# Attention vectors on TensorE, norms on GpSimd, mask ones on VectorE: the start of a graph-attention and mixture-of-experts kernel

## The chip, the cores and the metric

The kernel runs on one core of a Trainium2 chip. The metric is the device time of one execution in microseconds, as the median of several runs.

## What is computed

The input is `x` (1354 tokens, 256 features, float32) and a 0/1 adjacency matrix of 1354 x 1354. Two blocks are added to `x`, each behind a layer norm. The first is graph attention:

```python
h = inp @ W                        # inp = layernorm(x), W is 256 x 256
Wh1 = h @ a[:F_out, :]             # a is 512 x 1
Wh2 = h @ a[F_out:, :]
e = leaky_relu(Wh1 + Wh2.T, 0.2)
attention          =  softmax(where(adj > 0,  e, NEG_INF), axis=1)
negative_attention = -softmax(where(adj > 0, -e, NEG_INF), axis=1)
new = concatenate([attention @ inp, negative_attention @ inp], axis=1) @ wtrans
x = x + elu(new)
```

The second is a feed-forward block on `layernorm(x)`: a shared SwiGLU of width 512, and a routed one whose hidden layer is common to 8 experts, with one group of experts chosen by argmax and two experts of it weighted by a softmax.

Since `h @ a` is `inp @ (W @ a)`, the kernel computes no `h`: it makes the two vectors `W @ a` (256 values each) once, and multiplies the normalised input with them.

## The kernel before

**Tiles.** The tokens stand in T = 11 tiles of 128 for the stages that treat them as columns, and in 11 tiles of R = 124 rows for the main loop over output rows. C = 256, KC = 2 chunks of 128 features. Most matmuls are made of float16 pairs (a high part and a low part, three products). Every engine has one instruction list written out by hand. Semaphores set the order between engines; `link` is a semaphore that an engine raises by an instruction and at once waits for itself.

**The start (about the first 25 us).** SyncE issues `x` in three parts (`X_PARTS`: tiles 0 to 1, 2 to 5, 6 to 9) and the tail (tile 10) in two; then `gat_w` (256 KB), `gat_a` (2 KB, broadcast to all 128 partitions, 256 KB written), weight 0 (`wtrans`), the first adjacency tile, and weights 1 to 5 into the staging buffers. VectorE's `statistics` makes mean and variance of each tile (L850, L851). GpSimd makes the reciprocal root of the variance for each part of `NORM_PARTS` (L513 adds eps, L514 is a power of minus one half). VectorE's `norms` then waits for it and makes a scale (L857) and a bias (L858), standing between the statistics of later tiles. ScalarE's `normalise` (L626) applies them to tiles 0 to 7, GpSimd (L517) to tiles 8 to 10. TensorE transposes each normalised tile (`inp_transpose`, L1233) and issues matmuls without a use in between (`keep_busy`, L1217); ScalarE copies the result out as the high part (`inp_high`, L631) and VectorE makes the low part (`inp_low`, L863).

**The attention vectors.** After five low parts VectorE makes `W @ a` as four multiply-and-sum instructions over 256 columns (L887), scales them by W_SCALE, and splits them into two float16 parts (L889, L890), which raises `wa_ready`. TensorE then computes `t_row` (`st_row`, L1250, 18 matmuls), the per-token columns (`st_cols`, L1241 and L1242), and `s_row`.

**What follows.** ScalarE, after its last `inp_high`, converts weight 0 (L612), makes the first mask (L605, L607: it needs `mask_pad`, raised when the mask's columns hold their ones and pads), and copies `t_row` out (L650). VectorE waits for that copy, takes the maxima per row (L935), makes the columns (L904 to L917) and the shift (L943 to L949, raises `mcol_ready`). GpSimd splits weight 2 (`weight_split`: L531, L533, L535), waits for `mcol_ready`, splits weights 3 and 5, and then makes the low parts of the attention weights (L545). Later VectorE computes the mean token (`mean`, L1156 to L1161) between the scores of the first tile (L962). The main loop over tiles 2 to 10 follows from about 96 us on.

**The masks' ones.** GpSimd fills the two mask buffers `madj` with 1.0 (`mask_rows`, L505, 128 x 1408 bf16): the first ahead of the norms of the last part, the second behind its normalised tiles.

## Time and profile before

| | us |
|---|---|
| median of 3 runs | 355.86 (355.2 to 356.44) |
| the profiled execution, its own time | 355.03 |
| span of the profiled execution | 353.3 |
| around the span (355.03 less 353.3) | 1.7 |
| TensorE matmul busy | 331.4 (94%) |
| VectorE busy | 283.3 (80%) |
| ScalarE busy | 209.3 (59%) |
| GpSimd busy | 148.2 (42%) |
| mean granted TensorE clock | 0.989 of full |

Busy shares are means over the span, in which the first 96 us and the main loop differ: each of the 40 slices of the page is 8.83 us long. The chain that ended last is followed backwards from the last instruction, at each step to what released it.

### The profile page before, as it was taken

What the parts mean: (1) busy time and instruction counts of PE and PEld (TensorE: products, weight loads), DVE (VectorE), ACT (ScalarE), POOL (GpSimd) and SP (SyncE); (2) the same over time, 40 slices, a digit from 0 to 9 for tenths busy, and PEclk for the clock granted to TensorE, in tenths of its full rate; (3) what the DMA queues carried; (4) which work ended last, traced back from release to release, by engine and by line L of the source; (5) the groups of instructions that cost most, each with busy time, mean ns of one, the idle gap of its engine ahead of it and who ended that gap; (6) DMA issues with size and microseconds to landing.
All of it is one profiled execution on the core that took longest, in us unless ns stands there. A gap on an engine that the chain in (4) does not pass through costs nothing.

```text
span 353.3 us, 7643 instructions
## 1 busy us (share of the span) xinstructions
PE 331.4 (94%) x2931; PEld 233.0 (66%) x2932; DVE 283.3 (80%) x741; ACT 209.3 (59%) x394; POOL 148.2 (42%) x137
## 2 busy tenths in 40 slices
PE   7699788777799999999999999999999999999996
PEld 2264446673388588498497597597597597596663
DVE  4997896889979779779789789689689689675464
ACT  3589679779387287287286286386386385361130
POOL 6675653614356056056146145155155164162120
PEclk9999999989899999999999999999999999999999
DMA  7982940432002012012011011021020000000000
GB/s 220 297 255 81 238 117 2 141 98 77 0 16 78 0 22 74 0 24 71 0 36 59 0 49 46 1 62 33 0 73 16 0 16 2 0 19 2 4 12 13
DMA packets 10393, 19.90 MB, mean 56 GB/s; under 512 B 1973, under 2 KB 7333, under 8 KB 10357
## 3 DMA queue, kind: packets, MB, share of 16 engines
q1 hardware_dynamic: 10356, 19.41, 19.5%
q8 instruction: 23, 0.38, 0.5%
q14 instruction: 14, 0.11, 0.1%
HBM read 18.01 MB, written 1.39 MB: 55 GB/s over the span
## 4 chain that ended last, share of the span: by engine, by line
PE 75%; DVE 12%; ACT 6%; issue 3%; DMA 2%; POOL 1%; SPq 0%; DVEq 0%
PE psum L1348 15%; PE psum L1384 10%; PE psum L1385 10%; PE psum L1388 10%; PE psum L1312 6%; PE psum L1307 6%; PE psum L1308 6%; PE psum L1295 3%; DVE ew L838 2%; PE psum L1250 1%; ACT ramp L662 1%; DMA xall<-x 1%; PE psum L1366 1%; PE psum L1365 1%; PE psum L1369 1%
## 5 line engine op out<-in xcount | busy, mean ns | idle before, releaser
L545 POOL TENSOR_TENSOR work<-work 128x992 f16<-128x992 f32 (+3 forms) x33 | 72.6, 2201 | 45.8 <-ACT work L672 45.2
L1385 PE MATMUL psum<-ew,h_hi 128*128 128x512 f16 x164 | 62.1, 379 | 0.0
L1384 PE MATMUL psum<-ew,h_hi 128*128 128x512 f16 x164 | 62.1, 379 | 0.0
L1348 PE MATMUL psum<-flat_hi,in_hi 128*128 128x124 f16 (+1 forms) x352 | 59.5, 220 | 2.2 <-DVE gl L1006 2.2
L1348 PE MATMUL psum<-flat_hi,in_lo 128*128 128x124 f16 (+1 forms) x352 | 59.6, 220 | 0.0
L1348 PE MATMUL psum<-flat_lo,in_hi 128*128 128x124 f16 (+1 forms) x352 | 59.5, 220 | 0.0
L1307 PE MATMUL psum<-v_hi,work 128*128 128x257 f16 x242 | 54.8, 273 | 0.0
L1308 PE MATMUL psum<-v_lo,work 128*128 128x256 f16 x242 | 54.8, 273 | 0.0
L554 POOL TENSOR_TENSOR h_lo<-hid,h_hi 128x496 f16<-128x496 f32 (+1 forms) x22 | 30.7, 1395 | 36.5 <-ACT h_hi L701 36.5
L667 ACT ACTIVATE work<-work 128x992 f32<-128x992 f32 (+3 forms) x33 | 31.4, 951 | 21.8 <-DVE work L962 21.8
L1078 DVE SCALAR_TENSOR_TENSOR acc_o<-psum,comb,acc_o 128x256 f32<-128x256 f32 x43 | 20.8, 484 | 28.8 <-PE psum L1388 28.4
L1388 PE MATMUL psum<-ew,h_lo 128*128 128x512 f16 x164 | 42.1, 379 | 0.0
L962 DVE TENSOR_TENSOR work<-psum,ramp 128x496 f32<-128x496 f32 (+3 forms) x66 | 38.1, 618 | 4.4 <-PE psum L1295 4.0
L688 ACT ACTIVATE flat<-psum,lnsb 128x128 f32<-128x128 f32 x22 | 8.9, 453 | 50.9 <-PE psum L1320 50.9
L1348 PEld LDWEIGHTS psum<-flat_hi,in_hi 128*128 128x128 f16 x352 | 35.8, 102 | 2.5 <-issue 2.3
L662 ACT ACTIVATE ramp<-s_row,t_ramp 128x124 f32<-128x124 f32 (+1 forms) x121 | 36.3, 384 | 0.0
L935 DVE CUSTOM_DVE_ANT_0 ttr_out<-madj,t_row 128x1354 bf16<-128x1354 bf16 x22 | 35.9, 1630 | 0.0
L1348 PEld LDWEIGHTS psum<-flat_lo,in_hi 128*128 128x128 f16 x352 | 35.0, 99 | 0.2
L1348 PEld LDWEIGHTS psum<-flat_hi,in_lo 128*128 128x128 f16 x352 | 35.0, 99 | 0.0
L1312 PE MATMUL psum<-v_hi,work 128*128 128x257 f16 x242 | 32.1, 272 | 0.6 <-POOL work L545 0.6
L672 ACT ACTIVATE work<-work 128x992 f16<-128x992 f32 (+3 forms) x33 | 31.6, 956 | 1.0
L1388 PEld LDWEIGHTS psum<-ew,h_lo 128*128 128x128 f16 x164 | 16.0, 98 | 19.3
(196 smaller groups left out, 667.7 us busy)
## 6 DMA issues: line engine op xcount, KB each, us to landing
adj_sb<-adj SPq DMA_DIRECT2D x11, 592.4 KB
stage<-ex_out SPq DMA_DIRECT2D x8, 512.0 KB, 4.8
...
stage<-sh_in SPq DMA_DIRECT2D x2, 512.0 KB, 10.7
...
```

What stands on the lines that cost most here:

```text
L545: nc.gpsimd.tensor_tensor(scored(p_lo[:, u], t, u), scored(prob[:, u % 2], t, u), scored(p_hi[:, u], t, u), ALU.subtract).then_inc(plo_don ...
L662: nc.scalar.activation(ramp[:, j, 0:r], s_row[:, i], ACT.Relu, bias=t_ramp[:, j:j + 1], scale=1.0 - SLOPE).then_inc(ramp_ready, 1)
L672: nc.scalar.activation(scored(p_hi[:, u], t, u), scored(prob[:, u % 2], t, u), ACT.Copy).then_inc(phi_done, 1)
L935: prep.link(nc.vector.tensor_tensor_reduce(out=ttr_out[:, :], in0=madj[t % 2][:, 0:N], in1=t_row[:, 0:N], scale=1.0, scalar=-2 * BIG, op0= ...
L962: nc.vector.tensor_tensor(o3, q3, ramp[:, j0:j0 + n, 0:rows(t)], ALU.subtract if s else ALU.add).then_inc(z_done, 1)
L1307: mm(acc_ps[s][:, 0:VW], lhsT=p_hi[:, u, s, i], rhs=v_hi[:, j0 + j, s, 0:VW], start=(j0 + j == 0), stop=False)
L1308: mm(acc_ps[s][:, 0:C], lhsT=p_hi[:, u, s, i], rhs=v_lo[:, j0 + j, s, :], start=False, stop=False)
L1312: ins = mm(acc_ps[s][:, 0:VW], lhsT=p_lo[:, u, s, j * P:(j + 1) * P], rhs=v_hi[:, j0 + j, s, 0:VW], start=False, stop=(j0 + j == T - 1))
L1348: ins = mm(bank[:, c * P:c * P + rows(t)], lhsT=a[:, w, k, cols], rhs=b[:, k, 0:rows(t)], start=(n == 0), stop=(n == len(terms) - 1))
L1384: mm(bank, lhsT=h_hi[:, 1, k, :], rhs=ew[:, 0, k, cols], start=(k == 0), stop=False)
L1385: mm(bank, lhsT=h_hi[:, 1, k, :], rhs=ew[:, 1, k, cols], start=False, stop=False)
L1388: ins = mm(bank, lhsT=h_lo[:, 1, k, :], rhs=ew[:, 0, k, cols], start=False, stop=(k == KH - 1))
```

## The change

- The attention vectors are made on TensorE: four `matmul` calls in float32 (`attention_vectors`; a float32 matmul call is recorded as two instructions, so eight), with W transposed on the host as the stationary operand and `a` as a moving operand of two columns, into four columns of PSUM bank 1. They stand behind the transposes of tile 5 and four instead of eight `keep_busy` matmuls. VectorE scales and splits the result from PSUM in two instructions, in place of four multiply-and-sums, a cast and a subtraction. `gat_a` is loaded in a layout of 4 values per partition, 2 KB in all, in place of the broadcast.
- GpSimd makes the scale and the bias of the norms itself (a multiplication of the mean by -1, the variance scaled and moved, the power, and a product of two operands); VectorE's `norms` is gone. `NORM_PARTS` has five parts in place of four, the last with three tiles.
- The ones and pads of both masks are written by VectorE behind its first memsets, and so ahead of the statistics, as 704 float32 words per partition, each of them two bf16 ones.

```diff
-    NORM_PARTS = [(0, 2), (2, 4), (4, 6), (6, T)]
+    NORM_PARTS = [(0, 2), (2, 4), (4, 6), (6, 8), (8, T)]
...
-        ga_sb = early(2 * C).rearrange("p (k c) -> p k c", c=C)
-        wa_out = early(C)
+        ga_sb = sb("ga_sb", [P, KC, 2])
...
+        wa_ps = psum[:, 1, 4 * T:4 * T + 2 * KC].rearrange("p (k c) -> p k c", c=2)
...
-            sp.dma_start(ga_sb[:, :, :], gat_a.partition_broadcast(P)).then_inc(gat_in, 16)
+            sp.dma_start(ga_sb[:, :, :], gat_a).then_inc(gat_in, 16)
...
-            def mask_rows(m):
-                link(nc.gpsimd.memset(m[:, :], 1.0))
-                nc.gpsimd.memset(m[0:R, N:N + 1], -FAR)
-                nc.gpsimd.memset(m[0:R, N + 1:NP], -BIG).then_inc(mask_pad, 1)
-
             for a, b in NORM_PARTS:
-                if b == T:
-                    mask_rows(madj[0])
                 pool.wait_ge(stats0, b)
-                link(nc.gpsimd.tensor_scalar(rs0[:, a:b], mv0[:, a:b, 1], EPS, None, ALU.add))
-                nc.gpsimd.tensor_tensor(rs0[:, a:b], rs0[:, a:b], neg_half[:, a:b], ALU.pow).then_inc(rstd0, 1)
+                nc.gpsimd.tensor_scalar(norm0[:, 1, a:b], mv0[:, a:b, 0], -1.0, None, ALU.mult)
+                link(nc.gpsimd.tensor_scalar(rs0[:, a:b], mv0[:, a:b, 1], X_SCALE ** -2, EPS * X_SCALE ** -2, ALU.mult, ALU.add))
+                link(nc.gpsimd.tensor_tensor(norm0[:, 0, a:b], rs0[:, a:b], neg_half[:, a:b], ALU.pow))
+                nc.gpsimd.tensor_tensor(norm0[:, 1, a:b], norm0[:, 1, a:b], norm0[:, 0, a:b], ALU.mult).then_inc(normed0, b - a)
             for t in range(BY_ACT_ROWS, T):
                 pool.wait_ge(normed0, t + 1)
                 nc.gpsimd.tensor_scalar(inp[:, t, :], xall[:, t, :], norm0[:, 0, t:t + 1], norm0[:, 1, t:t + 1],
                                         ALU.mult, ALU.add).then_inc(inp_scaled, 1)
-            mask_rows(madj[1])
...
             nc.vector.memset(mcol[:, :, :], 0.0).then_inc(zeros, 1)
+            for m in madj:
+                link(nc.vector.memset(m[:, :].bitcast(F32), BF16_ONES))
+                nc.vector.memset(m[0:R, N:N + 1], -FAR)
+                nc.vector.memset(m[0:R, N + 1:NP], -BIG).then_inc(mask_pad, 1)
...
-            def norms(part):
-
-                a, b = NORM_PARTS[part]
-                dve.wait_ge(rstd0, part + 1)
-                link(nc.vector.tensor_scalar(norm0[:, 0, a:b], rs0[:, a:b], X_SCALE, None, ALU.mult))
-                nc.vector.scalar_tensor_tensor(out=norm0[:, 1, a:b], in0=mv0[:, a:b, 0], scalar=-1.0, in1=norm0[:, 0, a:b],
-                                               op0=ALU.mult, op1=ALU.mult).then_inc(normed0, b - a)
...
             dve.wait_ge(x_in[1], 16)
-            statistics(2, 3)
-            norms(0)
-            statistics(3, 5)
-            norms(1)
-            statistics(5, 6)
+            statistics(2, 6)
             dve.wait_ge(x_in[2], 16)
-            statistics(6, 8)
-            norms(2)
-            statistics(8, T - 1)
+            statistics(6, T - 1)
             dve.wait_ge(x_in[3], 32)
             statistics(T - 1, T)
             for t in range(5):
                 inp_low(t)
-            norms(3)
-
-            dve.wait_ge(gat_in, 32)
-            for k in range(KC):
-                for s in range(2):
-                    link(nc.vector.tensor_tensor_reduce(out=wa_out[:, :], in0=gw_sb[:, k, :], in1=ga_sb[:, s, :], scale=W_SCALE,
-                                                        scalar=0.0, op0=ALU.mult, op1=ALU.add, accum_out=wa[:, k, s:s + 1]))
-            link(nc.vector.tensor_copy(wa_parts[:, 0, :, :], wa[:, :, :]))
-            nc.vector.tensor_tensor(wa_parts[:, 1, :, :], wa[:, :, :], wa_parts[:, 0, :, :], ALU.subtract).then_inc(wa_ready, 1)
+
+            dve.wait_ge(wa_mm, 1)
+            link(nc.vector.tensor_scalar(wa_parts[:, 0, :, :], wa_ps, W_SCALE, None, ALU.mult))
+            nc.vector.scalar_tensor_tensor(out=wa_parts[:, 1, :, :], in0=wa_ps, scalar=W_SCALE, in1=wa_parts[:, 0, :, :],
+                                           op0=ALU.mult, op1=ALU.subtract).then_inc(wa_ready, 1)
...
+            def attention_vectors():
+
+                pe.wait_ge(gat_in, 32)
+                for k in range(KC):
+                    for c in range(KC):
+                        ins = mm(wa_ps[:, k, :], lhsT=gw_sb[:, c, k * P:(k + 1) * P], rhs=ga_sb[:, c, :], start=(c == 0), stop=(c == KC - 1))
+                ins.then_inc(wa_mm, 1)
+
             for t in range(TR):
                 inp_transpose(t)
-                keep_busy((0, 3, 1, 1, 1, 8)[t])
+                keep_busy((0, 3, 1, 1, 1, 4)[t])
+            attention_vectors()
```

## Rows read from the trace of the kernel before

**Rows 1.** The page's slices: busy tenths of TensorE.

```profile
PE   7699788777799999999999999999999999999996
```

**Rows 2.** Chain that ended last, in order of time: start us, us, what.

```profile
1.29 4.38 DMA xall<-x
```

**Rows 3.** Timeline, VectorE and GpSimd, first 18 us: start, us, engine, line, operation.

```profile
1.45 0.27 DVE L844 MEMSET bias_rows<- 128x256 f32 x1
...
5.70 0.43 DVE L850 BATCH_NORM_STATS2 bn<-xall 128x6 f32<-128x256 f32 x1 [1.08 <-DMA xall<-x]
...
7.32 0.22 POOL L513 TENSOR_SCALAR rs<-mv 128x2 f32<-128x2 f32 x1 [1.55 <-DVE mv L851]
...
7.62 0.72 POOL L514 TENSOR_TENSOR rs<-rs,neg_half 128x2 f32<-128x2 f32 x1
...
10.42 1.27 POOL L505 MEMSET madj<- 128x1408 bf16 x1
...
10.50 1.22 DVE L857 TENSOR_SCALAR norm<-rs 128x2 f32<-128x2 f32 x1
...
14.01 1.19 POOL L514 TENSOR_TENSOR rs<-rs,neg_half 128x5 f32<-128x5 f32 x1
...
15.79 2.06 POOL L517 TENSOR_SCALAR work<-xall,norm 128x256 f32<-128x256 f32 x3 [0.58 <-DVE norm L858]
```

**Rows 4.** DMA from issue to landing: x, and weights 1 and 2.

```profile
DMA to landing us min/median/max: 2.6/4.4/5.8
```

```profile
6.20 1.96 SPq L401 DMA_DIRECT2D stage<-sh_in  x2
...
DMA to landing us min/median/max: 10.6/10.7/10.8
```

**Rows 5.** Timeline: the attention vectors on VectorE.

```profile
18.16 0.92 DVE L889 CAST wa_parts<-wa 128x4 f16<-128x4 f32 x1
...
19.12 0.16 DVE L890 TENSOR_TENSOR wa_parts<-wa,wa_parts 128x4 f16<-128x4 f32 x1
```

**Rows 6.** TensorE: timeline rows, and float32 matmuls in the chain (start, us, what).

```profile
13.71 1.89 PE L1217 MATMUL psum<-fill 128*128 128x512 bf16 x8
...
18.48 0.38 PE L1233 MATMUL psum<-ident_f,work 128*128 128x128 f32 x2
...
19.34 0.39 PE L1250 MATMUL psum<-inp_hi,wa_parts 128*128 128x512 f16 x1 [0.26 <-DVE wa_parts L890]
```

```profile
99.28 0.35 PE psum L1326 x4
```

**Rows 7.** Timeline, ScalarE: the last high part and the copy of t_row.

```profile
18.90 0.38 ACT L631 ACTIVATE inp_hi<-psum 128x256 f16<-128x256 f32 x1
...
23.11 1.30 ACT L650 ACTIVATE t_row<-psum 128x1354 f32<-128x1354 f32 x1 [0.21 <-PE psum L1250]
```

**Rows 8.** Timeline, VectorE and GpSimd, 21 to 44 us.

```profile
21.65 2.98 POOL L535 TENSOR_TENSOR in_lo<-stage,in_hi 128x1024 f16<-128x1024 f32 x1
...
24.60 1.57 DVE L935 CUSTOM_DVE_ANT_0 ttr_out<-madj,t_row 128x1354 bf16<-128x1354 bf16 x1
...
36.24 1.26 DVE L962 TENSOR_TENSOR work<-psum,ramp 128x496 f32<-128x496 f32 x2 [2.62 <-PE psum L1295]
...
37.41 1.65 DVE L1156 TENSOR_TENSOR row_mean<-row_sum 128x2 f32<-128x2 f32 x1
...
39.75 2.07 POOL L545 TENSOR_TENSOR work<-work 128x992 f16<-128x992 f32 x1 [0.70 <-ACT work L672]
...
40.20 3.05 DVE L935 CUSTOM_DVE_ANT_0 ttr_out<-madj,t_row 128x1354 bf16<-128x1354 bf16 x1
```

**Rows 9.** Windows: us, busy (count) PE, PEld, DVE, ACT, POOL, then clock, DMA, GB/s.

```profile
11.00:12.00 1.00, 0.00 (x0) 0.00 (x0) 0.90 (x3) 0.00 (x0) 0.87 (x3) 1.00 1.05 230
```

```profile
30.00:32.00 2.00, 2.00 (x19) 1.02 (x17) 1.91 (x5) 2.00 (x6) 1.61 (x2) 1.00 0.00 0
...
90.00:92.00 2.00, 2.00 (x5) 0.71 (x6) 1.89 (x6) 0.40 (x2) 1.81 (x1) 0.50 0.00 0
```

8 lines of the change are left out of this document (4 added, 4 removed).

## The prediction

> **What bounds the kernel now.** I read the slices of the page first: TensorE is at nine tenths or more in nearly every slice from the twelfth on, and mostly lower before it, so there are two stages: a start of some 96 us with gaps, and a main loop that is TensorE's [rows 1]. The diff touches only the first 25 us. So the question is how much earlier the start's engines get to the loop; nothing in the loop changes. Then the chain that ended last: in the first 20 us it runs from the landing of x's second part (1.29 + 4.38 = 5.67) over VectorE's statistics and norms to the attention vectors, and then to TensorE [rows 2]. Then the timeline of each engine, with two questions per row: what did it wait for, and how long was it itself. Two rows show a stall inside the instruction: L857, two values per partition, took 1.22 us beside GpSimd's mask memset (10.42 + 1.27 = 11.69; L857 ended at 11.72), and L889, four values, 0.92 beside the second such memset, where L890 of the same size took 0.16 [rows 3, 5].
>
> **Statistics.** After the change VectorE has nothing between the statistics. The masks come first: 704 words against 0.27 us for 256 give 0.74 us each, some 1.8 us with the pads and the links for both, so VectorE is free at 3.8, where the first part of x lands at 0.8 + 2.6 = 3.4 [rows 4]. The statistics of tiles 0 and 1 then end at 5.0, still ahead of 5.70, at which the second part lands [rows 3]; cost nothing, and 0.7 us more would still be hidden by that wait. The third part of x landed at about 1.8 + 5.8 = 7.6 [rows 4]. A tile's statistics step takes 0.54 (an estimate: L850's 0.43 and 0.1 of links and aggregate), so tiles 2 to 10 run from 5.70 to 10.6. GpSimd, which waited for statistics at L513 [rows 3], doesn't wait any more after its second part.
>
> **GpSimd's chain becomes the pace.** A part now takes: multiplication 0.2, affine step 0.23, power 0.72 for two tiles, product, with some 0.08 between linked ones (7.54 to 7.62) [rows 3]. The product of two operands of two values has no row: it lies between L513's 0.22 (nearly no work per value) and L514's 0.72 (the power). I take 0.2, since L514's price grows by (1.19 - 0.72) / 3 = 0.16 per value, which is work of the power and not of an operand. That makes 1.5 us per part. Tile 3's statistics end at 6.9, so part two is done at 8.45, the next at 9.95 and 11.45, and the last, with three tiles, at 13.1. Before, L517, which waited for the last, began at 15.79. GpSimd's three tiles take 2.06, as before [rows 3]: 15.25 against 17.85. The second memset of ones is behind them no more, the first is no more between the parts.
> A rule of the Trainium skill speaks against this move: "GPSIMD Engine Reference", section "Engine selection", wants elementwise work on VectorE, since GpSimd is about twice as slow with two inputs. By it the five products would cost twice VectorE's 0.16, some 0.16 us more per part than on VectorE; the rows agree with neither side yet, as no short product is in them.
>
> **Attention vectors.** Removed from VectorE: four L887, a cast of 0.92 and a subtraction that ended at 19.28 [rows 5], for which TensorE waited [rows 6]. Added on TensorE: eight float32 instructions. Above, two float32 transposes of the same size take 0.38, which is 1.5 for eight; below, the four L1326 of the gate, with as few columns, advance the chain by 0.35, which is 0.7, and I take this nearer row [rows 6]. They start when four idle matmuls are through: tile 5 is transposed at 11.45, the fill before took 1.89 for eight [rows 6], so 12.6, and the result is there at 13.4. VectorE's two short instructions, as L890 [rows 5], give `wa_ready` at 13.8, or 14.6 by the upper bound. Neither ends last: TensorE needs it only behind the transposes of tile 10. Those start at 15.3 (GpSimd's last tile), a transposed tile (0.38) with its fill before the next matmul some 0.45, so `st_row` starts at 15.75 against 19.34 [rows 6]: 3.6 us earlier. Queued behind the new matmuls on TensorE are the transposes of tile 6, ready at 12.2 and then done at 13.75; tiles 7 to 9 follow at their own readiness, so the delay is gone before tile 10. The load of `gat_a` writes 2 KB in place of 256 KB, which takes about 1.1 us out of the DMA queue for all that is behind it (at 230 GB/s, as from 11 to 12 us [rows 9]).
>
> **What is late next.** ScalarE's last high part starts at 15.75 in place of 18.90; the weight and the mask behind it take as long as before, and it reaches `t_row` at 19.8 against 23.11 [rows 7]: 3.3 us. TensorE's path (columns, `s_row`, the values) is 3.5 earlier. Then three engines meet. Weight 2 landed at 7.2 + 10.8 = 18.0 [rows 4] and is the one thing here that follows the clock on the wall rather than the chain: with the shorter queue it lands at 17. GpSimd's three steps on it end at 21.3 if nothing stops them, and at 22.5 if VectorE's weight step gets in first. Before, L535 ended at 24.63, just as L935 began at 24.60 [rows 8]. Now L935 wants to begin at 21.3. What happens when they overlap is in the rows: L935 at 40.20 took 3.05 in place of 1.57, ending 1.5 after GpSimd's 39.75 + 2.07 = 41.82; and L1156, of two values, took 1.65 and ended at 39.06, just when GpSimd's instruction before L545 did (39.75 - 0.70 = 39.05) [rows 8]. So L935 waits 0 to 1.2 us; I take 1.0. This itself is hidden: VectorE later stands idle 2.62 us for TensorE ahead of L962 [rows 8]. But `mcol_ready`, and with it GpSimd's next two weights, come 2.3 instead of 3.3 us earlier, their last step ends at 36.75, and the mean's four short instructions wait for that. Behind them L935 waits for L545 as before. The sum at the end of that L935 is 40.4 against 43.25: 2.85 us earlier; without the collision 3.3.
> The Trainium skill, "SBUF — State Buffer", section "Who interferes with whom", says that VectorE with two SBUF inputs and a reading GpSimd instruction exclude each other for a whole instruction, the first one winning. By that rule, the rows of L935 and L1156 agree, and VectorE's new memsets and the statistics stay clear of GpSimd.
>
> **From there on** everything follows from the chain: the DMA engines moved nothing from 30 to 32 us [rows 9], so no load is late that could hold the rest at its old place, and the loads after it are issued when buffers come free. The loop takes what it took. I take 2.9 us. The profiled execution is 355.03 (span 353.3 and 1.7 around it), so it would be 352.1. The median of the runs shown is 0.8 above the profiled one, so the median becomes 355.86 - 2.9 = 353.0.
>
> **Rivals.**
> - *GpSimd's product is dear.* If it costs as much as the power (0.72), a part takes 2.05, the last is done at 15.3 and the gain shrinks by 2.2 to 0.7: 355.2, and a price halfway gives 354.1. For: L514 is the only two-operand row that short. Against: its growth per value. Chance 0.12.
> - *The gain is lost ahead of the loop.* In 40 to 96 us VectorE and GpSimd exclude each other many times; one turned pair costs up to 2.1 us (one L535 or L545) and could eat 2 us of the 2.9: 354.9 to 355.9. Against: past 43 us all of them hang on one chain and move together. Chance 0.10; the reverse, a pair that turns in favour (350.7 to 351.6), 0.07.
> - *Slower: the clock falls in the start.* Fewer idle matmuls, and the granted clock does fall to 0.50 after a lull at 90 to 92 us [rows 9]. The place would be 15.7 to 30 us, where TensorE's 18 matmuls, the columns and the values are the chain. At 1.2 instead of 2.4 GHz, a stretch of 2 us as the one shown does 1 us of work less; from 6 us at the low clock on the sign turns, and 8 us of the 14 give 355.86 - 2.9 + 4 = 357.0. Against: TensorE did nothing at all from 11 to 12 us and kept its full clock [rows 9], and the new order has no lull as long, since the parts come 1.5 us apart. The Trainium skill, "TensorE: Matmul & The Clock Gate", section "What's actually happening", takes a throttled clock as the default that activity lifts, which names the danger. Chance 0.05.
> - *My forecast*, 2.0 to 3.9 us less: 351.9 to 353.9. Chance 0.66.
>
> **How the numbers follow.** Faster by over 0.3% (1.07 us, about what a measurement of this kernel can tell from no change): the forecast, the favourable turn, half of the dear product and little of the second rival: 0.66 + 0.07 + 0.06 + 0.03 = 0.82. Same: 0.13. Slower: 0.05. The range reaches from 351.4, a turned pair in favour, to 354.9, into the dear product and the lost gain; what is left out holds some 0.2.
>
> **What would show it.** Right: no VectorE row of a few values above 0.3 us before 20 us; statistics done by 10.7; GpSimd's parts 1.5 us apart; `st_row` first at 15.7, `t_row` at 19.8, L935 lengthened by about 1 us, scores behind the second L935 at 40.5 and the first instructions of the loop some 2.9 us earlier, with the loop's own length unchanged. Wrong: GpSimd's product above 0.4; `st_row` held by `wa_ready`; a clock under 1.00 before 30 us; or a start that is 3.5 us earlier at 20 us and not at 96.

## The result, and the profile after

| | before | after |
|---|---|---|
| median, us | 355.53 (355.12 to 356.44, 4 runs) | 351.46 (350.21 to 356.55, 4 runs) |
| time after / time before | | 0.988 (95% interval 0.9858 to 0.9901) |
| profiled execution, its span | 353.3 | 349.6 |
| VectorE / GpSimd busy, us | 283.3 / 148.2 | 282.1 / 147.4 |

The kernel became faster, by 1.2%, more than the 0.8% I had forecast. The run of 356.55 is over 1.5% above the fastest and counts as slow, so it is left out of the ratio, and as it has no trace its cause isn't known; the other three lie at 350.2, 351.3 and 351.6, and the middle one is just under the range's low end of 351.4. The same kernel run again in a later series had a median of 352.26, inside the range, and a ratio of 0.9919 (0.989 to 0.9948). So what I got wrong is small, and it has to be found in the trace: its span is 3.7 us shorter, where I forecast 2.9.

The slices of the page after the change, TensorE and its granted clock. Against [rows 1] four of the first six slices are fuller, three of the eighth to eleventh are emptier, and the last 29 are the same. The clock's fifth slice (35 to 44 us) isn't full, which comes up below:

```profile
PE   8998898676699999999999999999999999999996
PEclk9999899999999999999999999999999999999999
```

The chain that ended last (start us, us, what). Before, it began with x's landing [rows 2]; now it runs over VectorE's memsets, GpSimd's parts, and TensorE:

```profile
2.98 0.66 DVE madj L841
...
4.97 0.23 POOL norm L506
...
11.72 0.86 PE psum L1197 x4
12.58 0.79 PE psum L1238 x8
...
15.74 0.43 PE psum L1230 x2
```

The timeline of VectorE and GpSimd in the first 16 us (start us, us, engine, line, operation); it answers to [rows 3] and [rows 5]:

```profile
2.98 0.65 DVE L841 MEMSET madj<- 128x704 f32 x1
...
3.73 0.41 DVE L848 BATCH_NORM_STATS2 bn<-xall 128x6 f32<-128x256 f32 x1
...
10.15 1.81 DVE L853 TENSOR_TENSOR inp_lo<-psum,inp_hi 128x256 f16<-128x256 f32 x5
13.40 0.16 DVE L868 TENSOR_SCALAR wa_parts<-psum 128x4 f16<-128x4 f32 x1 [1.45 <-PE psum L1238]
```

```profile
4.97 0.23 POOL L506 TENSOR_SCALAR norm<-mv 128x2 f32<-128x2 f32 x1 [0.64 <-DVE mv L849]
...
6.42 0.19 POOL L509 TENSOR_TENSOR norm<-norm 128x2 f32<-128x2 f32 x1
6.63 0.22 POOL L506 TENSOR_SCALAR norm<-mv 128x2 f32<-128x2 f32 x1
...
11.96 0.87 POOL L508 TENSOR_TENSOR norm<-rs,neg_half 128x3 f32<-128x3 f32 x1
...
13.39 1.64 POOL L512 TENSOR_SCALAR work<-xall,norm 128x256 f32<-128x256 f32 x3 [0.23 <-POOL norm L509]
```

The two VectorE stalls of [rows 3, 5] are gone, the statistics are done where the first low part begins (10.15), and GpSimd goes from part to part without a wait. TensorE and ScalarE, in answer to [rows 6] and [rows 7]:

```profile
12.42 0.95 PE L1238 MATMUL psum<-ga_sb,work 128*128 128x2 f32 x8
...
15.58 0.38 PE L1230 MATMUL psum<-inp_hi,wa_parts 128*128 128x512 f16 x1
```

```profile
15.56 0.38 ACT L625 ACTIVATE inp_hi<-psum 128x256 f16<-128x256 f32 x1 [0.15 <-PE psum L1213]
...
19.48 1.28 ACT L644 ACTIVATE t_row<-psum 128x1354 f32<-128x1354 f32 x1
```

SyncE's issues of weights 1 and 2, with the time to landing of these and weight 3, in answer to [rows 4]. Weight 2 was issued at 6.4 and landed 9.3 later, at 15.7, where before it landed at 18.0:

```profile
L401 SPq DMA_DIRECT2D stage<-sh_in x2: 352/396/440, 6.0 to 6.4; - x2
...
DMA to landing us min/median/max: 8.4/9.3/10.1
```

GpSimd and VectorE from 15 to 40 us, in answer to [rows 8]:

```profile
15.76 1.05 POOL L525 TENSOR_SCALAR in_hi<-stage 128x1024 f16<-128x1024 f32 x1 [0.73 <-DMA stage<-sh_in]
...
18.03 2.99 POOL L529 TENSOR_TENSOR in_lo<-stage,in_hi 128x1024 f16<-128x1024 f32 x1
...
33.27 2.13 POOL L529 TENSOR_TENSOR so_lo<-stage,so_hi 128x1024 f16<-128x1024 f32 x1
35.98 2.07 POOL L539 TENSOR_TENSOR work<-work 128x992 f16<-128x992 f32 x1 [0.59 <-ACT work L666]
```

```profile
20.95 1.57 DVE L915 CUSTOM_DVE_ANT_0 ttr_out<-madj,t_row 128x1354 bf16<-128x1354 bf16 x1
...
33.64 1.77 DVE L1136 TENSOR_TENSOR row_mean<-row_sum 128x2 f32<-128x2 f32 x1
...
36.54 2.94 DVE L915 CUSTOM_DVE_ANT_0 ttr_out<-madj,t_row 128x1354 bf16<-128x1354 bf16 x1
...
39.53 1.26 DVE L942 TENSOR_TENSOR work<-psum,ramp 128x496 f32<-128x496 f32 x2
```

L915 at 20.95 took 1.57 us, its bare length: GpSimd's L529 ended at 18.03 + 2.99 = 21.02, and the two passed each other by less than 0.1 us. This is the meeting for which I had put 1.0 us. The later two are there as before: L1136 ends (35.41) when GpSimd's L529 does (35.40), and L915 at 36.54 waits for L539.

Behind the mean the kernel after has a fall of TensorE's clock that the kernel before doesn't have at this place. TensorE stood idle for 2.2 us and then ran at the lower level (columns as in [rows 9]):

```profile
38.00:40.00 2.00, 2.00 (x8) 0.97 (x7) 1.97 (x3) 0.00 (x0) 0.06 (x1) 0.50 1.07 250
```

It cost nothing here, since scores(0,1), the scores behind the second L915 (at 39.53), waited for VectorE anyway: they are 3.76 us earlier than before, and the first scores, at 32.47 against 36.24, are 3.77 earlier.

### The profile page after: what moved, and what is told of

Its sections match the earlier page's. It is cut to its first block, busy times and chain, and to the rows that moved or that the text cites. A ratio compares the mean times of both kernels' runs of the same rounds, so it can differ in the third digit from the quotient of the medians.

```text
span 349.6 us, 7649 instructions
## 1 busy us (share of the span) xinstructions
PE 329.6 (94%) x2936; PEld 232.4 (66%) x2936; DVE 282.1 (81%) x731; ACT 209.3 (60%) x394; POOL 147.4 (42%) x143
## 4 chain that ended last, share of the span: by engine, by line
PE 77%; DVE 10%; ACT 7%; issue 3%; POOL 1%; DMA 1%; SPq 0%; DVEq 0%; POOLq 0%
PE psum L1337 15%; PE psum L1377 10%; PE psum L1374 10%; PE psum L1373 10%; PE psum L1301 6%; PE psum L1297 6%; PE psum L1296 6%; PE psum L1284 3%; DVE ew L832 2%; PE psum L1230 1%; ACT ramp L656 1%; PE psum L1354 1%; PE psum L1358 1%; PE psum L1355 1%; DVE work L942 1%
## 5 line engine op out<-in xcount | busy, mean ns | idle before, releaser
L539 POOL TENSOR_TENSOR work<-work 128x992 f16<-128x992 f32 (+3 forms) x33 | 72.6, 2201 | 45.3 <-ACT work L666 44.8
L1337 PE MATMUL psum<-flat_hi,in_hi 128*128 128x124 f16 (+1 forms) x352 | 57.9, 217 | 2.1 <-DVE gl L986 2.1
L1337 PE MATMUL psum<-flat_hi,in_lo 128*128 128x124 f16 (+1 forms) x352 | 58.0, 217 | 0.0
L1337 PE MATMUL psum<-flat_lo,in_hi 128*128 128x124 f16 (+1 forms) x352 | 57.9, 217 | 0.0
L915 DVE CUSTOM_DVE_ANT_0 ttr_out<-madj,t_row 128x1354 bf16<-128x1354 bf16 x22 | 35.8, 1625 | 0.0
## 6 DMA issues: line engine op xcount, KB each, us to landing
stage<-ex_in SPq DMA_DIRECT2D x2, 512.0 KB, 10.6
```

What stands on the lines that cost most here:

```text
L539: nc.gpsimd.tensor_tensor(scored(p_lo[:, u], t, u), scored(prob[:, u % 2], t, u), scored(p_hi[:, u], t, u), ALU.subtract).then_inc(plo_don ...
L915: prep.link(nc.vector.tensor_tensor_reduce(out=ttr_out[:, :], in0=madj[t % 2][:, 0:N], in1=t_row[:, 0:N], scale=1.0, scalar=-2 * BIG, op0= ...
L1337: ins = mm(bank[:, c * P:c * P + rows(t)], lhsT=a[:, w, k, cols], rhs=b[:, k, 0:rows(t)], start=(n == 0), stop=(n == len(terms) - 1))
```

## The experiments

All kernels in one table. The columns are starts in us: GpSimd's three normalised tiles; ScalarE's copy of `t_row`; GpSimd's split of weight 2 (to its end); VectorE's first maximum of maxima (and how long it took); the mean (start to end); the scores behind the second maximum, `scores(0,1)`; the eighth scores, with which the loop begins; then the span, the median and the ratio to before with its interval.

| kernel | tiles | t_row | weight 2 | maximum | mean | scores(0,1) | loop | span | median | ratio |
|---|---|---|---|---|---|---|---|---|---|---|
| before | 15.79 | 23.11 | 19.38–24.63 | 24.60 (1.57) | 37.41–39.68 | 43.29 | 99.89 | 353.3 | 355.53 | 1 |
| after | 13.39 | 19.48 | 15.76–21.02 | 20.95 (1.57) | 33.64–36.02 | 39.53 | 96.13 | 349.6 | 351.46 | 0.988 (0.9858–0.9901) |
| after_again | 13.38 | 19.47 | 15.61–20.86 | 20.94 (1.57) | 33.62–36.02 | 39.51 | 97.64 | 351.0 | 352.26 | 0.9919 (0.989–0.9948) |
| u_masks | 15.10 | 21.18 | 18.15–23.38 | 22.65 (2.16) | 35.34–39.77 | 41.90 | 101.95 | 355.3 | 354.89 | 0.9971 (0.9936–1.0007) |
| u_norms | 14.54 | 21.57 | 16.37–20.77 | 23.45 (1.57) | 35.74–40.17 | 42.29 | 102.58 | 356.0 | 357.5 | 1.0018 (0.9977–1.0059) |
| u_vec | 13.47 | 19.54 | 18.55–22.94 | 21.00 (3.36) | 35.41–37.86 | 41.27 | 99.45 | 352.9 | 354.64 | 0.9984 (0.9954–1.0014) |
| dma256 | 13.24 | 19.32 | 18.99–24.57 | 20.79 (1.79) | 33.47–34.95 | 38.41 | 95.11 | 348.6 | 350.72 | 0.9899 (0.9843–0.9954) |
| prod_twice | 14.54 | 20.62 | 16.15–21.40 | 22.09 (1.57) | 34.79–37.18 | 40.67 | 97.30 | 350.7 | 352.5 | 0.9941 (0.9922–0.996) |
| mean_free | 13.47 | 19.63 | 15.27–20.51 | 21.10 (1.57) | 33.78–34.35 | 37.02 | 95.09 | 348.5 | 348.9 | 0.9836 (0.981–0.9861) |
| before_mean | 15.48 | 22.81 | 19.07–24.32 | 24.28 (1.57) | 37.12–37.67 | 40.19 | 96.91 | 350.3 | 353.46 | 0.996 (0.9935–0.9986) |
| masks_mean | 14.60 | 20.68 | 17.65–22.90 | 22.15 (2.17) | 36.53–37.09 | 39.21 | 95.94 | 349.4 | 350.81 | 0.989 (0.9864–0.9917) |
| norms_mean | 14.52 | 21.55 | 16.23–20.63 | 23.43 (1.57) | 35.71–36.27 | 39.35 | 96.06 | 349.5 | 351.58 | 0.9929 (0.9904–0.9955) |
| vec_mean | 13.45 | 19.56 | 18.54–22.93 | 21.02 (3.33) | 33.73–34.29 | 36.49 | 96.97 | 351.9 | 353.48 | 0.9948 (0.9921–0.9975) |
| split_late2 | 13.41 | 19.48 | 17.67–22.41 | 20.95 (2.88) | 33.65–38.76 | 40.88 | 100.84 | 354.3 | 355.98 (one run) | |
| split_late_mean | 13.29 | 19.36 | 17.00–22.30 | 20.83 (2.89) | 35.21–35.77 | 38.06 | 96.23 | 349.6 | 351.54 | 0.9892 (0.9854–0.9929) |
| best1 | 12.71 | 20.81 | 16.34–21.58 | 22.28 (1.57) | 34.98–35.54 | 38.20 | 96.52 | 349.9 | 351.6 | 0.9908 (0.9876–0.9941) |
| merge_mean | 12.59 | 19.39 | 15.85–21.20 | 20.87 (1.75) | 33.56–34.12 | 36.97 | 95.09 | 348.5 | 350.36 | 0.9866 (0.9837–0.9895) |

The span less the loop's start is 253.3 to 253.5 in all of these but vec_mean (254.9): the loop is untouched, and what differs happens before it.

The way from scores(0,1) to the loop, though, isn't always the same. It takes 56.6 to 56.7 us in before, after, dma256, prod_twice, before_mean, masks_mean and norms_mean, and 58.1 to 58.3 in after_again, u_vec, mean_free, split_late_mean, best1 and merge_mean. These six have a fall of the granted clock (to 0.50 or 0.57) 52 to 56 us behind scores(0,1), just ahead of the loop; I call it the late fall. Five of the first group have one too (before, dma256, prod_twice, before_mean, norms_mean), but 47 to 51 us behind scores(0,1). In u_masks, u_norms, split_late2 and vec_mean it takes 60.0 to 60.5. As after and after_again are one kernel, 1.5 us of any difference in the columns loop and span can be this alone.

**The change run again (after_again).**

> The changed kernel itself, unedited, run again as the base for the others of this set. The first profile showed 351.3 us with the mean token done at 36.02 and the scores behind it at 39.53. In four kernels that differ little the time went from 350 to 359 us, so I expect more than one time for this one too: most runs near 350.2 to 351.6, some 354 to 356.

VectorE's rows are those of the first run within 0.05 us, and weight 2 is split 0.15 us earlier, until TensorE takes up its work behind a lull at 92.1 us; then the eighth scores start at 97.64 in place of 96.13. The windows (us; busy and count of PE, PEld, DVE, ACT, POOL; clock, DMA, GB/s), first of after_again, then of after:

```profile
90.00:92.00 2.00, 0.00 (x0) 0.00 (x0) 1.89 (x8) 0.00 (x0) 0.56 (x1) 0.93 0.00 0
92.00:94.00 2.00, 1.89 (x6) 1.01 (x7) 1.97 (x5) 1.13 (x3) 0.00 (x0) 0.50 0.00 0
```

```profile
90.00:92.00 2.00, 0.00 (x0) 0.00 (x0) 1.89 (x8) 0.00 (x0) 0.57 (x1) 1.00 0.00 0
92.00:94.00 2.00, 1.93 (x10) 1.04 (x11) 1.96 (x5) 1.23 (x3) 0.12 (x1) 1.00 0.00 0
```

TensorE is idle from 90 to 92 us in both. Behind that lull the granted clock was at its lower level (0.50, 1.2 GHz) in one execution and at full in the other, and that is 1.5 us. The kernel before has the lower level from 90 to 92 us [rows 9], but behind an earlier lull (busy 0.33 of 2 us from 88 to 90), and there it cost nothing: 56.60 us from scores(0,1) to the loop, as in after. Executions of one kernel can stand in groups 1.3 to 1.7 us apart (before_mean: four at 352.0 to 352.3, four at 353.4 to 353.6, two above 355), and medians of one kernel differ by up to 0.8 us (after 351.46 and 352.26, before from 354.84 to 355.53). The traces separate part of what the medians blur.

**Undoing one part each (u_masks, u_norms, u_vec).**

```diff
--- u_masks: the masks back on GpSimd, at their old places
+                if b == T:
+                    mask_rows(madj[0])
...
+            mask_rows(madj[1])
...
-            for m in madj:
-                link(nc.vector.memset(m[:, :].bitcast(F32), BF16_ONES))
--- u_norms: VectorE's norms and the four NORM_PARTS back
-                nc.gpsimd.tensor_scalar(norm0[:, 1, a:b], mv0[:, a:b, 0], -1.0, None, ALU.mult)
...
+            norms(0)
--- u_vec: the vectors on VectorE, the broadcast load, eight fills
-            attention_vectors()
...
+            sp.dma_start(ga_sb[:, :, :], gat_a.partition_broadcast(P)).then_inc(gat_in, 16)
```

> The changed kernel, with the masks' ones back on GpSimd at their old places (the first ahead of the norms of the last part, the second behind the three tiles). My theory: GpSimd's chain is the pace of the first 15 us, and in the changed kernel the last part's multiplication begins at 11.38. The fill of 1.27 us and its pads and link (1.4 in all) push it to 12.8, so the last float32 transposes go from 15.09 to some 16.5 and the copy of t_row from 19.48 to 20.9: 1.4 us of the gain are lost, some 352.7 on a profiled time of 351.3. The second fill delays the split of weight 2 as well, from 15.76 to about 18.2, so it ends near 23.5 and L915 (ready at 22.4) may wait up to 1 us for it: up to 353.7. Rival: the fills only hurt by the VectorE instruction of the norms that stood still beside them (1.05 us of L857), which is gone in the changed kernel, so that putting them back costs nothing.

> The changed kernel, with the norms as before: GpSimd makes the power, VectorE the scale and the bias between the statistics, four parts. Masks and attention vectors stay as changed. My theory: the last part is applied from about 14.6 on (before 15.67, less the 1.05 us in which L857 stood still beside the fill), so GpSimd's three tiles end at 16.7 in place of 15.03, the copy of t_row comes 1.6 to 1.8 us later than 19.48 and the kernel takes 352.9 to 353.1 beside a profiled 351.3. Rival: the chain over GpSimd (1.59 us per part) and the one over VectorE are about equally long once the fills are away, and the difference is under 0.5 us.

> The changed kernel, with the attention vectors as before: four multiply-and-sums on VectorE behind five low parts, eight idle matmuls, W as it is and a broadcast to all partitions (256 KB written). My theory: the vectors are ready at about 15.0 in place of 13.76, TensorE wants them at 15.4 to 15.6, so the computation itself costs 0 to 0.3 us. What costs is the 256 KB: weight 2 lands 1 to 2.3 us later than 15.7, GpSimd's step L529 then ends at 22 to 23.3 in place of 21.02, and L915, ready at 20.95, stands still 1 to 2.3 us beside it; the rest of the start follows by the same amount: 352.3 to 353.6 beside 351.3. Rival: the work that left VectorE (3.6 us of it) is the main gain of the change, and undoing it costs 2 us or more with L915 at its normal 1.57 us.

Each undone part alone brings the median back to that of before, within the intervals, and further than I had expected (352.7 to 353.7, 353, and 352.3 to 353.6). The executions spread, though: three of the ten of u_masks took 351.8 to 351.9, no more than some of after's, and its profiled one was the longest, 357.07. Three parts that are each worth the whole gain can't add up, so the trace has to say what each undoes. In u_masks `t_row` is 1.7 us later, in u_norms 2.1, in u_vec 0.06. The rest arises behind. First the mean, two values at a time, from the timeline of VectorE in u_masks:

```profile
35.73 1.99 DVE L1143 CAST inp_hi<-row_mean 128x2 f16<-128x2 f32 x1
37.75 2.02 DVE L1145 TENSOR_TENSOR inp_lo<-row_mean,inp_hi 128x2 f16<-128x2 f32 x1
```

Then, in the windows of u_masks (columns as above), the clock, and TensorE's busy time and counts:

```profile
38.00:40.00 2.00, 0.00 (x0) 0.00 (x0) 2.00 (x2) 1.44 (x5) 1.75 (x1) 0.52 1.12 159
40.00:42.00 2.00, 1.57 (x4) 0.59 (x5) 1.97 (x5) 0.00 (x0) 0.00 (x0) 0.50 1.08 287
42.00:44.00 2.00, 2.00 (x8) 1.05 (x7) 2.00 (x4) 0.81 (x1) 0.00 (x0) 0.50 1.02 252
```

The mean took 4.4 us in u_masks and u_norms, 2.4 in the kernel after: the same four instructions, met by two GpSimd steps instead of one (L1143 ended when GpSimd's step of 35.56 + 2.13 did, L1145 with that of 37.69 + 2.07). TensorE stood idle for it, and its granted clock fell to 0.50 and stayed there to 44 us. Scores(0,1) of u_masks is 2.4 us later than in after, and 4.3 us are lost at the scores that after has at 50.59 (54.88 here), so another 1.9 are lost behind the low clock. The loop is 5.8 later, but the last 1.5 of it is the late fall that after_again shows too. In u_norms the same three figures are 2.8, 4.8 and 6.5; in u_vec 1.7, 1.8 and 3.3, so the middle fall cost nothing there. This clock fall is the rival that I gave 0.05, at another place (38 us, not 16 to 30) and with a longer idle time of TensorE in front of it (4.3 us, against 2.2 in after), which is the mean's, not that of fewer idle matmuls.

**The load alone (dma256).** The kernel after, with the old 256 KB load back beside the new 2 KB one:

```diff
+            sp.dma_start(spare_row[:, :], gat_a.rearrange("p k s -> (p k s)").partition_broadcast(P)).then_inc(dummy_in, 16)
```

> The changed kernel, with one more load: the 512 values of a written to all 128 partitions (256 KB) into a spare tile, just behind gat_a, as the kernel before had it. Nothing waits for it but the end. My theory: weight 2 lands 1 to 2.3 us later (17 to 18.0 in place of 15.7), L529 ends at 22 to 23.3 and L915 takes 2.6 to 3.9 us in place of 1.57; time 352.3 to 353.6 beside a profiled 351.3, all of it from the collision. Rival: the load is hidden, since no engine waits for a DMA at that place (time within 0.3 us).

`t_row` didn't move (19.32), weight 2's split began at 18.99 in place of 15.76, and the time was 350.7, not longer than after's, where I had expected 352.3 to 353.6. The steps of GpSimd, and VectorE's maximum, in dma256:

```profile
20.12 1.04 POOL L531 TENSOR_SCALAR stage<-stage 128x1024 f32<-128x1024 f32 x1
21.25 3.32 POOL L533 TENSOR_TENSOR in_lo<-stage,in_hi 128x1024 f16<-128x1024 f32 x1
```

```profile
20.79 1.79 DVE L919 CUSTOM_DVE_ANT_0 ttr_out<-madj,t_row 128x1354 bf16<-128x1354 bf16 x1
```

and the same two in u_vec:

```profile
20.81 2.13 POOL L529 TENSOR_TENSOR in_lo<-stage,in_hi 128x1024 f16<-128x1024 f32 x1
```

```profile
21.00 3.36 DVE L918 CUSTOM_DVE_ANT_0 ttr_out<-madj,t_row 128x1354 bf16<-128x1354 bf16 x1
```

In dma256 the maximum arrived during GpSimd's middle step and got in between it and the last, which then took 3.32 in place of 2.13. In u_vec it arrived 0.19 us after the last step had begun, and waited it out. So the 256 KB load isn't costly in itself; it puts weight 2 in another phase to `t_row`, and in which of GpSimd's steps the maximum arrives decides who waits.

**The mean without the lock (mean_free).** By the lock I mean that one of the two engines stands still for the rest of the other's instruction, as in the rows above. The sum goes to PSUM, and the two instructions behind it take their one wide operand from there:

```diff
-                link(nc.vector.tensor_tensor(row_mean[:, :], row_sum[:, 0, :], row_sum[:, 1, :], ALU.add))
-                nc.vector.tensor_scalar(row_mean[:, :], row_mean[:, :], 1.0 / N, None, ALU.mult).then_inc(row_mean_done, 1)
+                nc.vector.tensor_reduce(mean_ps, row_sum[:, :, :].rearrange("p h k -> p k h"), AX_X, ALU.add).then_inc(row_mean_done, 1)
...
-                nc.vector.tensor_copy(inp_hi[:, :, N], row_mean[:, :]).then_inc(row_mean_done, 1)
+                nc.vector.tensor_scalar(inp_hi[:, :, N], mean_ps, 1.0 / N, None, ALU.mult).then_inc(row_mean_done, 1)
```

> The changed kernel, with the four short instructions of the mean token made so that none has two operands in SBUF or is a plain copy or scale from SBUF to SBUF: a reduction into PSUM, and two instructions that read PSUM. My theory: between 33 and 40 us VectorE's short instructions stand still beside GpSimd's weight steps, for 2.4 us in the changed kernel (L1136 took 1.70) and for 4.4 in the one with the fills on GpSimd. Without it the mean is done at about 34.4 in place of 36.02, the second L915 begins at 35.4 ahead of GpSimd's L539, takes 1.57, and the scores (0, 1) start at 37.0 in place of 39.5; TensorE doesn't idle around 35 us and keeps its clock. Time 348.5 to 350 against 351.3, and less spread. Rival: the wait only moves to the second L915, which ends with L539 at 38.0 as before, and the scores stay at 38 to 39.5; time within 1 us.

Timeline of VectorE in mean_free:

```profile
33.78 0.15 DVE L1137 TENSOR_REDUCE psum<-row_sum 128x2 f32<-128x4 f32 x1
33.98 0.17 DVE L1139 TENSOR_SCALAR inp_hi<-psum 128x2 f16<-128x2 f32 x1
34.18 0.17 DVE L1141 SCALAR_TENSOR_TENSOR inp_lo<-psum,inp_hi 128x2 f16<-128x2 f32 x1
```

All three ran while GpSimd's 2.13 us step (from 33.42) was under way, and none waited. Scores(0,1) came 2.5 us earlier, at 37.02, the clock was full from 36 to 42 us, and at 348.9 us this is faster than both kernels, with a smaller spread (348.7 to 350.2). Its profiled execution had the late fall, so its span is only 1.1 us shorter than that of after, and 2.5 shorter than that of after_again, which had it too. The Trainium skill, "SBUF — State Buffer", section "Who interferes with whom", says that a VectorE instruction with at most one SBUF input, outside its two-port modes, doesn't contend with GpSimd, and that `tensor_reduce` never does; these three rows agree.

**The same mean in the other kernels (before_mean, masks_mean, norms_mean, vec_mean).** With the mean's edit in each, what a part is worth can be read with that lock out of the way.

> The kernel before the change, with nothing changed but the lock-free mean. My theory: there too the mean and the maximum behind it lost 2.6 us beside GpSimd: the scores (0, 1) come at 40.7 in place of 43.29 and the time falls from 354.9 to about 352.3. The change and the lock-free mean then add up: 352.3 - 3.4 = 348.9. Rival: the lock only cost in the changed kernel, as its engines meet at another phase (time above 354).

> The kernel with the masks' ones back on GpSimd, with the same lock-free mean. That kernel had t_row 1.7 us later than the changed one, but scores (0, 1) 2.4 later, scores (1, 0) 4.3 later and a span 5.7 longer in its profile. My theory: what it lost beyond 1.4 to 1.7 us came from the mean (4.4 us for four short instructions, each one waiting out one GpSimd step), and from TensorE's clock, which fell in the lull that this made. With the lock-free mean the mean takes 0.8 us, the clock holds, and the time is 1.4 to 1.7 us above that of the changed kernel with the lock-free mean. Rival: the extra loss has another cause, and this kernel stays 3 us or more above it.

> The changed kernel with the lock-free mean, and with the norms back as before (GpSimd the power, VectorE scale and bias). With the ordinary mean this showed t_row at 21.57 in place of 19.48 and a span of 356.0 in place of 349.6, most of it behind 35 us. My theory: the norms on GpSimd are worth the shift of t_row, 2.0 us, and no more; with the lock-free mean the time is 350.7 to 351.1 beside 348.9. Rival: they are worth 3 us or more even so.

> The changed kernel with the lock-free mean, and with the attention vectors back on VectorE (with the broadcast load of 256 KB). With the ordinary mean t_row stayed at 19.54, but L918, the first maximum, took 3.36 us since GpSimd's last step on weight 2 began 0.2 us ahead of it. My theory: the computation on VectorE costs nothing, and the load costs between 0 and 2 us, by the side on which that step falls: 349 to 350.8 beside 348.9, with more spread than it. Rival: the vectors on TensorE are worth more than 2 us by themselves.

Against mean_free (348.9, scores(0,1) at 37.02): the masks on VectorE are worth 1.9 us by the median and 2.2 at scores(0,1) (350.81; 39.21), the norms on GpSimd 2.7 and 2.3 (351.58; 39.35), and the lower group of its runs, at 351.2, shows 2.3 too. For vec_mean my expectation of the time failed: scores(0,1) came at 36.49, even 0.5 earlier, but the median is 353.48. Here are GpSimd's rows and a window (columns as above) of vec_mean:

```profile
35.11 3.32 POOL L530 TENSOR_TENSOR so_lo<-stage,so_hi 128x1024 f16<-128x1024 f32 x1
38.39 5.42 POOL L540 TENSOR_TENSOR work<-work 128x992 f16<-128x992 f32 x2
```

```profile
42.00:44.00 2.00, 2.00 (x6) 0.76 (x5) 1.97 (x6) 0.00 (x0) 1.82 (x1) 0.50 0.99 226
```

The first maximum met GpSimd's last step on weight 2 (3.33 in place of 1.57), so the next weights came 1.7 us later; their last step was held up itself, and L540 began at 38.39 in place of 36.14. TensorE waited 2.4 us for it (to 40.52) and then ran at the lower clock, and the scores that mean_free has at 48.19 come at 51.42: 3.2 us later. The spans differ by 3.4 (351.9 against 348.5), but not from this alone: 1.9 are left at the loop's start, as mean_free has the late fall and vec_mean doesn't, and 1.5 arise in the loop, in that execution alone. So making the vectors on TensorE doesn't shorten the way to `t_row` (19.56 against 19.63), and what the traces show it to be worth comes from weight 2's phase. By the medians it is worth the most of the three, 4.6 us; no run has the vectors on VectorE without the 256 KB load, so the two aren't fully separated. Before_mean shows that the old kernel had the same wait at the mean: scores(0,1) 3.1 us earlier (0.3 of it is there at `t_row` already), but the median, 353.46, only 1.4 under the 354.84 of before in the same series, where I had expected 352.3.

**GpSimd's part, one product longer (prod_twice).**

```diff
+                link(nc.gpsimd.tensor_tensor(rs0[:, a:b], norm0[:, 1, a:b], norm0[:, 0, a:b], ALU.mult))
```

> The changed kernel, with GpSimd's product of each part issued twice, the first time into a buffer that nothing reads, with a link behind it. My theory: each part takes 0.28 to 0.30 longer, GpSimd never waits for statistics from its first part on, so the last part is 1.4 to 1.5 later, at 14.6, and the copy of t_row 1.4 later at 20.9. The time follows only if no order between VectorE and GpSimd turns: 352.7 or, with the mean caught by more GpSimd steps, up to 356. Rival: GpSimd's chain has slack against ScalarE's tiles (0.77 us each) and the copy of t_row moves by under 0.7.

Five parts later GpSimd's tiles start 1.15 us later, `t_row` 1.14, scores(0,1) 1.14, the span 1.1: what is added to GpSimd's chain reaches the end in full. That is 0.23 a part, where I had expected 0.28 to 0.30; the median, 352.5, is 1.0 above the first of after and 0.2 above the second. Each added product took 0.20:

```profile
6.31 0.19 POOL L509 TENSOR_TENSOR rs<-norm 128x2 f32<-128x2 f32 x1
6.65 0.20 POOL L510 TENSOR_TENSOR norm<-norm 128x2 f32<-128x2 f32 x1
```

**The disputed meeting, forced (split_late, split_late2, split_late_mean).** A spare memset ahead of the split of weight 2 delays it, so that VectorE's first maximum falls into GpSimd's last step:

```diff
+            pool.wait_ge(staged[2], 16)
+            nc.gpsimd.memset(spare_ones[:, :], 1.0)
```

> The changed kernel, with a memset of 1408 bf16 ones into a spare tile ahead of GpSimd's split of weight 2, behind the wait for that weight. It rebuilds what the prediction had assumed: a last step on weight 2 that runs while the first maximum L915 wants to start. VectorE's L832 (ready at 16.9) now goes first, GpSimd's three steps start at about 18.0, 19.1 and 20.3, and L915, ready at 20.95, waits for the last one's end at 22.4. My theory: L915 takes 2.9 to 3.0 in place of 1.57, mcol and GpSimd's weights 3 and 5 come 1.4 later, the mean is done at 37.4 and the time is 352.4 to 353 beside 351.5. Rival: the slack behind L915 (2.6 us of VectorE waiting ahead of the scores) takes it up and nothing moves.

> The kernel after with one addition: ahead of the split of weight 2 GpSimd sets 1408 bfloat16 values per partition of a spare tile (its wait for the weight comes first), so that the split of weight 2 stands later by that one instruction and VectorE's first maximum of maxima (1.57 us alone) falls into one of the three GpSimd steps of 2.1, 1.1 and 3.0 us. Theory of the prediction (the first maximum waits out the GpSimd step it meets): the maximum takes 3.2 to 4.6 us in place of 1.57, its end moves from 22.52 to between 24.0 and 25.5 us, the gather of the maxima from 26.4 to about 28 to 29.5, and scores(0,1) from 39.53 to about 41 to 42.5. Rival (VectorE gets in between two GpSimd steps, as in the run with an additional 256 KB load): the maximum stays under 2 us, and scores(0,1) moves only by what the weights' lateness moves GpSimd, under 0.7 us.

> The same addition (GpSimd sets 1408 bfloat16 values of a spare tile ahead of the split of weight 2) with the row mean free of the lock (its sum in PSUM), to be set against the run that has the mean's change alone: scores(0,1) at 37.02 us, 348.9 us. Theory of the prediction: the first maximum meets a GpSimd step and waits it out, and that is all that is lost: scores(0,1) 1.5 to 3 us later, at 38.5 to 40, and the time 1.5 to 3 us longer, 350.4 to 352. Rival one (VectorE gets in between two steps): scores(0,1) within 0.7 us of 37.02 and the time within 1 us of 348.9. Rival two (the wait sets off a fall of TensorE's granted clock): scores(0,1) as in the theory, but the eighth scores later by 2 us or more beyond that, and a time of 352.5 or above.

The median of split_late is 355.37 (ratio 0.9973, 0.994 to 1.0005), where I had expected 352.4 to 353, and three of its ten took 350.6 to 353.0. Its profiled execution took 569 us at a mean granted clock of 0.559, and isn't read here; split_late2 is the same kernel, run once more. Its rows, and windows behind:

```profile
20.28 2.13 POOL L530 TENSOR_TENSOR in_lo<-stage,in_hi 128x1024 f16<-128x1024 f32 x1
```

```profile
20.95 2.88 DVE L918 CUSTOM_DVE_ANT_0 ttr_out<-madj,t_row 128x1354 bf16<-128x1354 bf16 x1
...
34.74 1.99 DVE L1142 CAST inp_hi<-row_mean 128x2 f16<-128x2 f32 x1
```

```profile
38.00:40.00 2.00, 0.59 (x2) 0.28 (x3) 2.00 (x4) 0.00 (x0) 0.73 (x1) 0.50 1.05 319
40.00:42.00 2.00, 2.00 (x7) 0.67 (x5) 1.97 (x4) 0.00 (x0) 0.00 (x0) 0.50 0.99 256
```

With everything until 20.95 as in after, the maximum now takes 2.88 in place of 1.57: 1.3 us, a little less than the 1.6 that the theory gave at least. The first scores hide it, as I had said (32.47 in both; in the pair without the mean's lock they don't, 34.04 against 32.61). But the gather of the maxima, and GpSimd's next weights, end 1.3 later (36.70 against 35.40), the mean meets two more steps (to 38.76 against 36.02), scores(0,1) is 1.35 later, and TensorE's low clock behind the mean (idle for 5.0 us, then at 0.50 to 42 us) makes it 3.2 at the scores that after has at 50.59 (53.79 here). The loop starts 4.7 us later; the last 1.5 come with a late fall (0.74 and 0.50 from 94 to 98 us), which after_again has without any meeting. By the median of split_late the whole gain is gone. In split_late_mean, without the mean's lock, the same 1.32 us leave 1.04 at scores(0,1) (38.06 against 37.02) and 1.1 in the span, 349.6 against 348.5; the median is 2.6 us longer, with runs from 350.0 to 353.7. The third rival of that run, a clock fall behind the wait, didn't take place in its trace.

**Two versions on top (best1, merge_mean).** best1 has the mean's edit, the attention vectors behind tile 3, and for the last part no bias: GpSimd's tiles as (x - mean) * scale. merge_mean has the first two, and tiles 4 to 7 as one part:

```diff
--- best1
-                nc.gpsimd.tensor_scalar(inp[:, t, :], xall[:, t, :], norm0[:, 0, t:t + 1], norm0[:, 1, t:t + 1],
-                                        ALU.mult, ALU.add).then_inc(inp_scaled, 1)
+                nc.gpsimd.tensor_scalar(inp[:, t, :], xall[:, t, :], mv0[:, t, 0:1], norm0[:, 0, t:t + 1],
+                                        ALU.subtract, ALU.mult).then_inc(inp_scaled, 1)
--- merge_mean
-    NORM_PARTS = [(0, 2), (2, 4), (4, 6), (6, 8), (8, T)]
+    NORM_PARTS = [(0, 2), (2, 4), (4, 8), (8, T)]
```

> A version meant to be faster than both: the changed kernel with the lock-free mean, with the three last tiles normalised on GpSimd as (x - mean) * scale, so that the last part needs no negated mean and no product, and with the attention vectors placed behind the transposes of tile 3, where TensorE waits anyway. GpSimd's three tiles then begin at 12.8 in place of 13.4, the transposes of tiles 6 to 9 are not held up by the vectors, and t_row should be copied 0.6 to 0.9 earlier, at 18.6 to 18.9. The maximum L915 then comes at 20.1 to 20.4 and meets GpSimd's last step on weight 2, which may take 0 to 0.6 of it. Time 348.0 to 348.9 beside 348.9. Rival: all of it is lost to that meeting (349 or more).

> The changed kernel with the lock-free mean, with four parts of norms (0 to 1, 2 to 3, 4 to 7, 8 to 10), and the attention vectors behind the transposes of tile 3. Each part costs GpSimd 0.7 us of fixed steps beyond the power, so the last part is done at about 12.2 in place of 13.16; ScalarE's tiles 4 to 7 start 0.5 later and end at 13.4, and the last transposes come at 14.6 in place of 15.1. The copy of t_row is at 19.0; time 348.3 to 348.9 beside 348.9 of the lock-free mean alone. Rival: the phase against GpSimd's steps on weight 2 turns and L915 loses up to 1 us: 349 to 350.

Both miss. In best1 the tiles start 0.76 us earlier than in mean_free, and then take more than twice as long:

```profile
12.71 3.65 POOL L519 TENSOR_SCALAR work<-xall,mv,norm 128x256 f32<-128x256 f32 x3
```

In merge_mean they start 0.9 earlier and take what they took, and `t_row` still starts at 19.39, 0.24 earlier: TensorE's own queue of transposes and fills ends last then, its last transposes beginning at 15.06, against 15.29 in mean_free, though GpSimd was through at 14.24. In after, GpSimd's last tile ended at 15.03, and TensorE's queue alone would have come to it at about 14.95 (an estimate: the transposes of tile 6 at 13.23 and four steps of 0.43). So shortening one alone gives little, while lengthening one costs in full (prod_twice). Neither beats mean_free.

## Why the prediction was right or wrong

| step | predicted | measured |
|---|---|---|
| statistics done | 10.6 | 10.2 |
| one GpSimd part / its product | 1.5 / 0.2 | 1.59 / 0.19 |
| parts done | 8.45, 9.95, 11.45, 13.1 | 8.25, 9.84, 11.41, 13.16 |
| attention vectors ready | 13.8 | 13.8 |
| `st_row` | 15.75 | 15.58 |
| last high part / `t_row` | 15.75 / 19.8 | 15.56 / 19.48 |
| weight 2 landed | 17 | 15.7 |
| L935's wait beside GpSimd | 1.0 | 0 |
| end of the second L935 | 40.4 (2.85 earlier) | 39.48 (3.77 earlier) |
| span | 2.9 less | 3.7 less |

**The step that failed** is the term "L935 waits 0 to 1.2 us; I take 1.0", which took the 3.3 us at `t_row` down to 2.85 at the end of the second L935. The mechanism is real: where the meeting takes place VectorE waits out GpSimd's step (u_vec, vec_mean, split_late2). But it didn't take place here, since weight 2 landed 2.3 us earlier and not 1.0, at 15.7. The time is that of the rival "a pair that turns in favour (350.7 to 351.6)", to which I had given 0.07, though I had looked for such pairs from 40 to 96 us, and this one stands at 21. I had taken only the bytes of the shorter queue. SyncE's issues shrank too: the two of weights 1 and 2 stand at 0.83 us in all, where [rows 4] show 1.96, so that weight 2 was issued 0.8 us earlier, and landed after 9.3 us and not 10.8. GpSimd was done at 21.02, not at 22.5. That is 0.45 us of the 0.9 by which the sum was short. Another 0.33 lies in front of it: the last high part 0.19 earlier than I had it, since GpSimd's three tiles took 1.64 and not the 2.06 of [rows 3], and `t_row` 0.13 closer behind it. The rest, 0.1, is GpSimd's L539 starting 0.1 sooner behind its weights. The forecast of the time, 353.0, missed by more than the sum did, by 1.5: I had put the median 0.8 above the profiled execution, and in the first series it stood 0.2 above it (351.46 against 351.3), in the second 0.5 below.

**The price of that step was wrong as well, in the other direction.** I counted the meeting at 0.45 us at the end. Forced, it costs 1.35 at scores(0,1), since it moves the mean into two further GpSimd steps, and 3.2 behind the low clock of TensorE that followed; of the 4.7 at the loop, 1.5 is the late fall. With the split of weight 2 begun at 17.00, 17.67 or 18.55 the two met, with 15.76 or 18.99 they didn't: by the medians of after and split_late, 3 to 4 us hang on when one split begins. "Gain lost ahead of the loop" at 0.10, described as one turned pair of up to 2.1 us, was the right rival at the wrong place (the pairs that turned stand at 21 and from 34 to 40 us, not behind 40), with too small a price and, by the runs with one part undone, too small a chance: four kernels close to this one (u_masks, u_norms, u_vec, split_late) lost nearly all of it by their medians.

That the meeting was missed is itself in part luck. With the same loads and the same issue at 6.4 us, weight 2 landed after 8.8 us in mean_free, 9.3 in after, 9.9 in u_norms and 10.0 in split_late2, so between 15.2 and 16.4. Whether some executions of the kernel after meet in this way isn't shown, as only two have traces, and both missed it.

**Right, and for the reason given:** the price of GpSimd's product, which was the largest unknown (0.19 to 0.20, so the rival of a dear product is out); the vectors' eight matmuls near the lower bound (0.79 in the chain); that they don't end last (the page's chain runs over them, but tile 10's transposes began at 15.09, right behind GpSimd's last tile at 15.03, and prod_twice moved with GpSimd in full); and that everything past 43 us moves together (3.76 at scores(0,1), at the loop's start 3.76, in the span 3.7). In after_again the late fall takes 1.5 of this, and its span is 2.3 us shorter than before's. By the Trainium skill's "GPSIMD Engine Reference", section "Engine selection", the product would cost twice VectorE's time; with two or three values per partition it costs 0.19 to 0.20 against VectorE's 0.16 to 0.17, so the rule's factor doesn't show at this size.

**Right by luck:** the end of the parts. A part is 1.59 and not 1.5, but the chain begins with the first part at 4.97 and not with the second after x's landing. For the same reason the masks' memsets aren't free, as I had it with 0.7 us to spare: they end at 3.81, 0.1 after x's first part landed (3.7), and stand in the chain that ended last.

**Not settled:** why the granted clock falls in one execution and not in another with the same trace before it, as at 92 us. How many executions of each kernel have which fall isn't known either, as only one of each was profiled, so the medians can't be taken apart in full.
